# Weight and low-rank loads of an attention layer issued inside the normalization loop

## The edit

A third buffer set `wbig` holds four chunks of `wT` in the second half of `KT`. The first four `wT` loads are issued in turns 2 to 5 of the normalization loop, the two `D2` loads and the first `wqT` load in turn 12. The additions stay behind the loop, and each issues the load of the chunk four further on. The second `wqT` load comes behind them; it and the later ones no longer wait for `Weff`. The groups that write the second half of `KT` wait for the last addition.

```diff
+    wbig = at("wbig", [NP, 4, E], F32, o_KT + 16384)
...
+        def mk_wT(ec):
+            c_wT[ec] = S.emit("sync", lambda g, e=ec: g.dma_start(
+                out=wbig[:, e % 4, :], in_=wT_d[e * NP:(e + 1) * NP, :]),
+                waits=[("sDVE", v_weff[ec - 4] if ec >= 4 else None)],
+                inc=f"sB{ec % 4}", amt=16)
+        def mk_weff(ec):
+            v_weff[ec] = S.emit("vector", lambda g, ec_=ec: g.tensor_add(
+                Weff[:, ec_, :], wbig[:, ec_ % 4, :], D2[:]),
+                waits=[(f"sB{ec % 4}", c_wT[ec]), ("sD2", c_d2b[0])], inc="sDVE")
+        def emit_wdma(idx):
...
+            if idx == 0:
+                ww = [("sDVE", a_apply[11])]
+            elif idx == 1:
+                ww = [("sPE", p_tp[NTT - 1])]
+            else:
+                ww = [("sPE", p_wdone[idx - 2])]
+            c_w[idx] = dma("sync", wsb[idx % 2][:], src3[:, :, half * 512:(half + 1) * 512],
+                           waits=ww, sem=f"sW{idx % 2}")
         for t in range(NTT + 3):
             if t < NTT:
                 a_load(t)
...
                 a_transp(t - 2)
+            if 2 <= t <= 5:
+                mk_wT(t - 2)
+            if t == 12:
+                dma("sync", D2[0:64, :], disha_d,
+                    waits=[("sDVE", a_apply[9])], sem="sD2")
+                c_d2b[0] = dma("sync", D2[64:128, :], disha_d, sem="sD2")
+                emit_wdma(0)
         c_hs = dma("sync", hsel[:], hsel_d, sem="sCst")
-        dma("sync", D2[0:64, :], disha_d, waits=[("sDVE", a_apply[NTT - 1])], sem="sD2")
-        c_d2b = dma("sync", D2[64:128, :], disha_d, sem="sD2")
...
         for ec in range(ECH):
-            c_wT[ec] = dma("sync", wbuf[ec % 2][:], wT_d[ec * NP:(ec + 1) * NP, :],
-                           waits=[("sDVE", v_weff[ec - 2] if ec >= 2 else None)],
-                           sem=f"sW{ec % 2}")
...
-                           waits=[("sPE", p_wdone[idx - 2] if idx >= 2 else p_tp[NTT - 1]),
-                                  ("sDVE", v_weff[ECH - 1])],
...
-        emit_wdma(0)
+            mk_weff(ec)
+            if ec + 4 < ECH:
+                mk_wT(ec + 4)
         emit_wdma(1)
...
+                        if pi == 1 and half == 1:
+                            ew.append(("sDVE", v_weff[ECH - 1]))
```

More of the change, by code:

```diff
@@ L144, in build_program @@
     SEMS = ("sX0", "sX1", "sX2", "sX3", "sW0", "sW1", "sWO", "sCst", "sD2",
-            "sSH0", "sSH1", "sO0", "sO1", "sO2", "sO3", "sLA",
+            "sSH0", "sSH1", "sO0", "sO1", "sO2", "sO3", "sB0", "sB1", "sB2", "sB3", "sLA",
             "sLB", "sDBG", "sPE", "sACT", "sDVE", "sGP")
@@ L249, in a_copy @@
                 xnT[:, :, t * NP:(t + 1) * NP], s), waits=[("sPE", p_tp[tt])], inc="sACT")
+        v_weff = [None] * ECH
+        c_wT = [None] * ECH
+        c_d2b = [None]
+        wsrc = [wqT_d, wqT_d, wkT_d, wkT_d, wvT_d, wvT_d]
+        c_w = [None] * 6
+        p_wdone = [None] * 6
+        evac_psC = [None, None, None, None]
+        gi = 0
+        def mk_wT(ec):
[8 more added lines that the diff above has]
+        def emit_wdma(idx):
+            src3 = wsrc[idx].rearrange("(ec p) o -> p ec o", p=NP)
+            half = idx % 2
+            if idx == 0:
[6 more added lines that the diff above has]
+                           waits=ww, sem=f"sW{idx % 2}")
         for t in range(NTT + 3):
@@ L262, in build_program @@
                 a_transp(t - 2)
+            if 2 <= t <= 5:
[5 more added lines that the diff above has]
+                emit_wdma(0)
         c_hs = dma("sync", hsel[:], hsel_d, sem="sCst")
-        dma("sync", D2[0:64, :], disha_d, waits=[("sDVE", a_apply[NTT - 1])], sem="sD2")
-        c_d2b = dma("sync", D2[64:128, :], disha_d, sem="sD2")
-        v_weff = [None] * ECH
-        c_wT = [None] * ECH
         for ec in range(ECH):
-            c_wT[ec] = dma("sync", wbuf[ec % 2][:], wT_d[ec * NP:(ec + 1) * NP, :],
-                           waits=[("sDVE", v_weff[ec - 2] if ec >= 2 else None)],
-                           sem=f"sW{ec % 2}")
[L274 to L287, removed]
-                           waits=[("sPE", p_wdone[idx - 2] if idx >= 2 else p_tp[NTT - 1]),
-                                  ("sDVE", v_weff[ECH - 1])],
-                           sem=f"sW{idx % 2}")
-        emit_wdma(0)
+            mk_weff(ec)
+            if ec + 4 < ECH:
+                mk_wT(ec + 4)
         emit_wdma(1)
```

## What the kernel has to compute

```python
xn = layernorm(x)
q = shape_heads((xn @ wq.T + bq) * scaling)      # 16 heads of 64
k = shape_heads(xn @ wk.T + bk)
v = shape_heads(xn @ wv.T + bv)
attn = softmax(q @ k.T + causal_mask)
s = (attn @ v) @ wo.T + bo
# feed-forward branch; disha is 64 x 1024, pooled sums every 64th column of xn
g = silu(xn @ weight.T + pooled @ disha)
x = x + s * g
```

## Baseline

| | before |
|---|---|
| median of 3 runs (lowest) | 816.3 us (814.86) |
| profiled execution's own time | 818.07 us |
| span of its slowest core, core 3 | 816.5 us (all cores 807.6 to 816.5) |
| TensorE busy | 653.6 us, 80% |
| VectorE / ScalarE busy | 251.8 / 343.8 us |
| mean granted TensorE clock, core 3 | 0.895 |

### One profiled run, no edit

The page is one execution under the profiler, slowest core; times in us unless marked ns, Lnnn a source line. Parts: engine busy times, 40 slices in busy tenths (PEclk is TensorE's granted clock), DMA queues, the critical chain, the costliest instruction groups (busy, mean ns, idle before and its releaser), DMA issues.

```text
span 816.5 us, 8790 instructions; the slowest of 8 cores (807.6 to 816.5 us)
## 1 busy us (share of the span) xinstructions
PE 653.6 (80%) x2784; PEld 239.0 (29%) x2784; DVE 251.8 (31%) x372; ACT 343.8 (42%) x387; POOL 102.0 (12%) x164
## 2 busy tenths in 40 slices
PE   0552099999999999877698878899886999888755
PEld 0442034444433344322122221223221233222111
DVE  5882234444433300022332234222203222200154
ACT  0332000000000033455467764667884688888600
POOL 0000000000000000054122321112220112121101
PEclk9999999999999999955579995889996899999768
DMA  3214611011100000030021110211102011000022
GB/s 96 76 41 129 168 38 52 1 52 53 51 1 1 1 0 1 19 105 21 13 65 40 39 53 14 71 40 34 46 14 59 19 34 46 32 8 7 10 68 91
DMA packets 25696, 34.86 MB, mean 43 GB/s; under 512 B 4898, under 2 KB 19362, under 8 KB 25652
## 3 DMA queue, kind: packets, MB, share of 16 engines
q1 hardware_dynamic: 23092, 25.91, 11.5%
q0 software_dynamic: 2560, 8.39, 2.7%
HBM read 21.63 MB, written 8.39 MB: 37 GB/s over the span
## 4 chain that ended last, share of the span: by engine, by line
PE 68%; DVE 15%; DMA 6%; issue 5%; ACT 3%; SPq 2%; DVEq 1%; POOL 0%; ACTq 0%; POOLq 0%
PE PS L325 14%; PE PS L660 12%; PE PS L621 10%; PE PS L664 8%; PE PS L348 7%; PE PS L372 7%; PE Q L483 6%; ACT PT L634 3%; DVE OddB L555 3%; DVE OddA L553 3%; DMA wbuf<-wT 2%; DVE L L589 2%; DVE xn L231 2%; PE Q L440 1%; DVE st L206 1%
## 5 line engine op out<-in xcount | busy, mean ns | idle before, releaser
L634 ACT ACTIVATE PT<-PS,neg 128x1024 f16<-128x1024 f32 (+1 forms) x320 | 302.9, 990 | 123.1 <-PE PS L625 120.4
L660 PE MATMUL PS<-PT,Vp 128*65 128x512 f16 (+1 forms) x320 | 133.0, 416 | 42.0 <-DVE OddB L555 41.8
L643 POOL TENSOR_TENSOR PT<-PT,tri 128x256 f16<-128x256 f16 x128 | 84.7, 673 | 641.0 <-ACT PT L634 639.1
L325 PE MATMUL PS<-xnT,wsb 128*128 128x512 f16 x512 | 114.8, 389 | 32.0 <-DMA wsb<-wqT 32.0
L621 PE MATMUL PS<-QT,KT 64*128 64x512 f16 (+1 forms) x320 | 125.3, 392 | 11.3 <-ACT PT L634 8.1
L664 PE MATMUL PS<-PT,Vp 128*65 128x512 f16 (+1 forms) x320 | 127.4, 398 | 0.0
L625 PE MATMUL PS<-QT,KT 64*128 64x512 f16 (+1 forms) x320 | 126.4, 396 | 0.0
L553 DVE CAST OddA<-PS 65x512 f16<-65x512 f32 x32 | 22.0, 687 | 241.8 <-PE PS L664 215.9
L378 ACT ACT_TABLE_LOAD x1 | 1.3, 1283 | 216.4 <-PE PS L372 216.4
L325 PEld LDWEIGHTS PS<-xnT,wsb 128*128 128x128 f16 x512 | 51.0, 100 | 95.8 <-issue 40.9
L483 PE MATMUL Q<-woT,AttnOT 128*128 128x512 f16 x256 | 77.4, 401 | 1.8 <-DVE AttnOT L449 1.1
(11 more groups left out here) (39 smaller groups left out, 355.4 us busy)
## 6 DMA issues: line engine op xcount, KB each, us to landing
out<-esb POOLq DMA_DIRECT2D x32, 256.0 KB, 2.4
xin<-x SPq DMA_DIRECT2D x16, 256.0 KB, 2.6
wbuf<-wT SPq DMA_DIRECT2D x8, 512.0 KB, 4.1
QT<-x SPq DMA_DIRECT2D x32, 128.0 KB, 2.8
wsb<-wqT SPq DMA_DIRECT2D x2, 1024.0 KB, 9.6
wsb<-wkT SPq DMA_DIRECT2D x2, 1024.0 KB, 6.9
wsb<-wvT SPq DMA_DIRECT2D x2, 1024.0 KB, 6.8
woT<-woT SPq DMA_DIRECT2D x1, 2048.0 KB, 11.4
```

The lines of the kernel that those rows point to most:

```text
L325: g.matmul(ps, wsb[w][:, ec_, o_ * NP:(o_ + 1) * NP], xnT[:, ec_, t_ * 512:(t_ + 1) * 512], start=first, stop=last))
L634: g.activation(PT[sl_][:, :, o:o + n], PS6[:, 2 * par_:2 * par_ + 2, o:o + n], AF.Exp, bias=neg2[:]), waits=we, inc="sACT")
L643: g.tensor_tensor(PT[sl_][:, :, o:o + NP], PT[sl_][:, :, o:o + NP], t, ALU.mult),
L660: S.emit("tensor", lambda g: g.matmul(psO(0, 65, 0, o, o + n), Vp[:, s_, (2 * p_) * 65:(2 * p_) * 65 + 65], PT[sl_][:, 0, o:o + n], start= ...
```

## On the chip

Run time went down by 2.4%.

| | before | after |
|---|---|---|
| median (8 runs each, same chip) | 816.13 us | 796.15 us (795.3 to 798.24) |
| ratio, with 95% interval | | 0.9762 (0.975 to 0.9774) |
| profiled execution's own time | 818.07 us | 798.24 us |
| span of its slowest core, core 3 in both | 816.5 us | 796.7 us |
| TensorE busy, that core | 653.6 us | 655.1 us (82%) |

The kernel is 2.4% faster, 20.0 us. A few executions in which one die ran disturbed are left out of all ratios, and out of the times of the experiments.

A forecast was written before the change was run, and what follows sets the result against it. TensorE was taken to bound the kernel from 103 us on, and loads ahead of that. Removing 32.0 us and giving back 8 and 1.5 gains 22.5 us: 794 us, range 787 to 802.

The forecast's parts named there:

- The main cause: Between last transposes and first projection matmul: wT loads, additions and first wq load leave the path, removing 32.0 us.
- The delay of normalization: Normalization loop: x loads of tiles 13 to 15 queue behind the wq load; tile 13 lands at 60 us, costing 8 us.
- both parts of the delay: Before tile 13's x load: wq's wait for the apply of tile 11, ending at 51.91, then its 1 MB, 6.9 us.
- The wait for the additions: Start of projections: VectorE finishes all eight additions before emptying the first PSUM buffer; TensorE waits 1 to 3 us.
- The early wT loads: Normalization loop: issued between x loads that go out about four tiles ahead of use, they should delay x little.
- The sum: Whole kernel: 32.0 us removed, 8 and 1.5 given back, a gain of 22.5 us.
- a lower clock: TensorE's 653.6 busy us: mean granted clock 0.895 to 0.84 adds 43 us, ending about 837; chance of slower 0.03.

## Review

### Why the prediction was right

The forecast was 794 us in a range of 787 to 802; measured were 796.15.

The main cause. Before, TensorE stood still for 32.0 us on the slowest core (25.8 to 32.1 on the eight) between the last transposes and the first projection matmul, while eight wT loads with their additions, and then the first wq load, ran one after the other. The change moves four wT loads and the wq load under normalization, and in its trace the first projection matmul starts at 80.23 us in place of 103.01. Both moves are needed: with the wT loads early and the wq load still behind Weff, the kernel took 801.9 us, 0.98 of the kernel before on the same chip (818.59); with the wq load early and the wT loads still behind normalization, it took 804.0 us, a ratio of 0.9819; the change with both has 0.9762.

The delay of normalization. The forecast said that the x loads of tiles 13 to 15, now behind the wq load in an in-order queue, would land at 60 us and cost 8 us. Tile 13 landed by 61.4, and the last transposes ended 9.5 us later (80.44 against 70.97). The mechanism was shown by moving the wq load, with the two D2 loads just ahead of it, behind the last x load: the wq load was issued at nearly the same moment, normalization was not late at all, the matmuls started at 70.9 us, and the kernel reached a ratio of 0.9609 in place of 0.9762 (785.5 to 788.1 us). The forecast had both parts of the delay, the wait and the megabyte: with the same wait on a 32 KB load, and the megabyte behind the x loads, VectorE idled for 4.73 us in place of 9.22. The term was 1.5 us too small on this core. The megabyte took 7.0 us, nearly the 6.9 forecast; but the wait ended 0.4 us later than assumed, and tile 13 landed some 2 us behind the megabyte, where the forecast left about 1. VectorE's idle time there was 6.5 to 9.6 us on the eight cores, 8.2 in the mean, so 8 us was close to the mean and small for the slowest core.

The wait for the additions. The forecast was 1 to 3 us after four groups of matmuls; the trace has 1.89 (0 to 1.9 on the eight cores), after exactly 32 matmuls. With the last four additions moved between the evictions the wait vanished and the stretch from the first projection matmul to attention took 1.3 us less, but no gain in the kernel's time could be told from the spread. The forecast's reason, that VectorE must finish all additions ahead of the first eviction, held; with the wT loads behind normalization this wait grew to 8.49 us.

The early wT loads. They were forecast to delay x little. In the trace, the apply of tile 11 came 0.37 us later than before (51.47 against 51.10), which is within the spread of the cores (51.0 to 51.6 before).

The sum. Forecast: 32.0 - 8 - 1.5 = 22.5 us. Measured on core 3: matmuls 22.8 us earlier, 1.9 given back in the wait, 1.4 won since the projections of q and k were busy for 113.4 in place of 114.8 us: attention 22.3 us earlier. That 22.5 and 22.3 lie so close is partly luck: the delay and the wait cost 1.6 us more than forecast, and the quicker projections, which the forecast did not have, won most of it back. The end came 19.8 us earlier. What the sum lacked is 2.5 us in attention, which the forecast's sum held unchanged. On that core it ran at a lower granted clock (0.64 against 0.68 in its first 100 us, 0.85 against 0.86 behind them). The forecast had named a lower clock as the way to a slower kernel, from 0.895 to 0.84 at 43 us; the mean granted clock did go from 0.895 to 0.885. Over the cores, attention's length goes with the clock behind the first 100 us rather than in them: before, one core took 470.0 us at 0.88 and another 473.3 at 0.87, with 0.62 in its first 100 us; after, two took 475.3 and 476.3 at 0.85. No run changed the clock alone, so this is not shown as the cause, nor is the change shown to have a part in it. Attention lasted 468.1 to 474.8 us on the eight cores before and 471.1 to 476.3 after, 1.7 us longer in the mean, and the spread between cores is larger than that.

### What to carry to other kernels

A load that is issued early on an in-order queue also moves everything issued behind it: both its wait and its bytes. Before moving one, look at what stands behind it that an engine needs sooner, and issue that first; here the place of one 1 MB load was worth 6 to 9.5 us of the projections' start, 8.1 in the mean of the eight cores, where the whole change gained 20.0. And when a load comes off the path, follow the buffers to the next wait: early weights alone let TensorE run only as far as its PSUM buffers reach.

### What the runs showed of the hardware that was not expected

The attention stage, the same instructions in every kernel here, did not take the same time: on the slowest core 473.8 us before and 476.3 after (816.5 less 342.7, 796.7 less 320.4), and between the eight cores of one execution it differed by up to 6.7 us (468.1 to 474.8 before). Differences of 1 to 2 us between kernels therefore have to be read from the stage that was edited, not from the total; with the additions moved that stage showed 1.3 us that the total did not.

The landing of loads varied between cores. In the changed kernel the same 1 MB wq load took 5.4 to 8.7 us to land, and the first projection matmul started anywhere from 77.0 to 80.4 us; with the x loads issued first it started from 70.7 to 71.1.
